# Gathers and scatters of a graph kernel: landing waits taken out, a wait on written descriptors put in

## What was changed

Each indirect transfer now also increments a semaphore (`engine_sem=s_gen`) when its descriptors are written, and each waits before it is issued until the one two places back in POOL's order has done that. Gathers no longer wait for a landing, and the wait for a free place in the ring is made once per group of 4 and not before each transfer. The scatters keep their waits on landings and get the new one as well.

```
+QUEUE = 2
 LAND = 8
-FLIGHT = 3
...
+            issued = itertools.count()
+
+            def queue_free():
+                n = next(issued)
+                if n >= QUEUE:
+                    pool.wait_ge(s_gen, n - QUEUE + 1)
+
             def gather_src(rows, c, e):
                 for r in range(TPC):
                     t = c * TPC + r
-                    if e < RS:
-                        pass
-                    elif e - RS < NCH:
+                    if r == 0 and e >= RS + NCH:
+                        pool.wait_ge(b_t, e - RS - NCH + 1)
+                    elif r == 0 and e >= RS:
                         pool.wait_ge(a_t, e - RS + 1)
-                    else:
-                        pool.wait_ge(b_t, e - RS - NCH + 1)
-                    if e >= FLIGHT:
-                        pool.wait_ge(l_src[(e - FLIGHT) % RS * TPC + r], 16 * ((e - FLIGHT) // RS + 1))
+                    queue_free()
                     nc.gpsimd.indirect_dma_start(
+                        engine_sem=s_gen,
                         out=g_src[:, e % RS, row(r)], out_offset=None, in_=rows,
...
-            def gather_dst(c, e):
+            def gather_dst(c):
                 for r in range(TPC):
                     t = c * TPC + r
-                    if c >= RD:
+                    if r == 0 and c >= RD:
                         pool.wait_ge(e_u, c - RD + 1)
-                    pool.wait_ge(l_src[(e - FLIGHT + 1) % RS * TPC + r], 16 * ((e - FLIGHT + 1) // RS + 1))
+                    queue_free()
                     nc.gpsimd.indirect_dma_start(
+                        engine_sem=s_gen,
                         out=g_dst[:, c % RD, row(r)], out_offset=None, in_=x,
...
             def scatter(rows, c, landed, rows_done):
...
                     if t >= LAND:
                         pool.wait_ge(landed[t % LAND], 16 * (t // LAND))
+                    queue_free()
                     nc.gpsimd.indirect_dma_start(
+                        engine_sem=s_gen,
                         out=rows, out_offset=bass.IndirectOffsetOnAxis(ap=end_i[:, t:t + 1], axis=0),
                         in_=nat[:, t, :], in_offset=None).then_inc(landed[t % LAND], 16)
```

More of the change, by code:

```diff
@@ L3 @@
 from contextlib import ExitStack
+import itertools
 P = 128
@@ L152, in gnn_kernel @@
         s_epsc = sem("s_epsc")
+        s_gen = sem("s_gen")
         s_zero = sem("s_zero")
@@ L292, in _ @@
                     pool.wait_ge(s_prep, 12)
-                    gather_dst(EARLY[c], c)
+                    gather_dst(EARLY[c])
             for c in range(NCH):
@@ L302, in _ @@
             for c in range(RD - SEAM, RD):
-                gather_dst(c, NCH)
+                gather_dst(c)
             for k in range(LAND):
@@ L309, in _ @@
                 if RD <= c + AHEAD < NCH:
-                    gather_dst(c + AHEAD, NCH + c)
+                    gather_dst(c + AHEAD)
             for c in range(NCH):
```

## The computation

```
def conv(X):
    msg = X[src] @ W_msg + edge_attr @ W_edge
    agg = segment_max(msg, dst, N); agg = where(agg == -inf, 0, agg)
    return agg + X @ W_root + b
c1 = leaky_relu(conv(x)); c2 = leaky_relu(conv(c1))
out = layernorm(x + c2)
```

## Baseline

| | |
|---|---|
| median of 3 runs | 1742.61 us (1732.72 to 1745.13) |
| the profiled execution | 1745.07 us, span 1743.2 us |
| PE busy | 1114.6 us (64%) |
| DVE busy | 842.4 us (48%) |
| ACT busy | 683.4 us (39%) |
| POOL busy | 933.7 us (54%) |
| DMA, mean of the span | 143 GB/s |
| chain that ended last | PE 36%, another core or an unknown queue 34%, issue 14%, ACT 11% |

### Profiler output for the unedited kernel

The page is one execution under the profiler, slowest core; times in us unless marked ns, Lnnn a source line. Parts: engine busy times, 40 slices in busy tenths (PEclk is TensorE's granted clock), DMA queues, the critical chain, the costliest instruction groups (busy, mean ns, idle before and its releaser), DMA issues.

```text
span 1743.2 us, 17632 instructions
## 1 busy us (share of the span) xinstructions
PE 1114.6 (64%) x4312; PEld 732.1 (42%) x4312; DVE 842.4 (48%) x1879; ACT 683.4 (39%) x1669; POOL 933.7 (54%) x986
## 2 busy tenths in 40 slices
PE   2574666731487742998776778778776421189994
PEld 1232333310254521665554555555554310166663
DVE  2233344401365622876664566555654210178884
ACT  0233343401254522663443444443443200167664
POOL 7565656666656574004564556565665666613223
PEclk8786778855755555557776887677776565585555
DMA  5575766731687832556433434434433210125652
GB/s 155 165 207 146 204 179 200 226 111 44 222 291 278 298 101 80 181 173 173 116 97 112 106 106 128 116 95 125 121 97 110 62 65 36 53 91 187 198 182 76
DMA packets 105949, 248.96 MB, mean 143 GB/s; under 512 B 26640, under 2 KB 27536, under 8 KB 105848
## 3 DMA queue, kind: packets, MB, share of 16 engines
q1 hardware_dynamic: 67432, 161.21, 30.4%
q0 software_dynamic: 31360, 48.23, 10.9%
q10 hardware_dynamic: 7056, 38.40, 6.0%
HBM read 141.94 MB, written 105.80 MB: 142 GB/s over the span
## 4 chain that ended last, share of the span: by engine, by line
PE 36%; another core or an unknown queue 34%; issue 14%; ACT 11%; DVE 4%; ACTq 0%; POOL 0%; POOLq 0%; DVEq 0%; SPq 0%
PE ps L448 10%; PE ps_z L458 9%; ACT yo L605 4%; PE ps_m L438 3%; PE ps_r L542 3%; PE ps_t L434 2%; PE ps_r L544 2%; PE ps_n L506 2%; PE ps_n L505 2%; PE ps_r L438 2%; ACT c1t L579 1%; ACT yo L588 1%; ACT nat L672 1%; ACT xd L571 1%
## 5 line engine op out<-in xcount | busy, mean ns | idle before, releaser
L458 PEld LDWEIGHTS ps_z<-wr,c1t 97*128 97x128 f32 x1568 | 310.3, 276 | 271.4 <-issue 270.0
L458 PE MATMUL ps_z<-wr,c1t 97*128 97x96 f32 x1568 | 301.8, 358 | 97.0 <-DVE yo L781 61.9
L448 PE MATMUL ps<-xtb,wr 97*96 97x512 f32 x392 | 310.6, 888 | 14.7 <-issue 9.5
L283 POOL DMA_INDIRECT out<-nat,end_i x196 | 187.8, 958 | 213.6 <-POOLq L315 139.8
L261 POOL DMA_INDIRECT g_src<-agg_table,src_i x196 | 186.8, 953 | 180.5 <-PE ps_t L434 121.6
L272 POOL DMA_INDIRECT g_dst<-in_x,own_i x196 | 185.0, 944 | 180.9 <-DVE ps_n L860 132.4
L261 POOL DMA_INDIRECT g_src<-in_x,src_i x196 | 185.5, 947 | 119.3 <-issue 53.4
L283 POOL DMA_INDIRECT agg_table<-nat,end_i x196 | 187.8, 958 | 106.8 <-issue 64.5
L766 DVE SCALAR_TENSOR_TENSOR ps_z<-ps_z,xn 128x384 f32<-128x384 f32 x196 | 109.5, 559 | 267.5 <-ACT yo L588 137.8
L605 ACT ACTIVATE yo<-yo,shift,rstd 128x96 f32<-128x96 f32 x638 | 238.2, 459 | 0.5 <-DVE shift L755 0.5
L438 PE MATMUL ps_m<-xe,wm 128*96 128x512 f32 x196 | 141.5, 810 | 133.1 <-issue 84.3
(11 more groups left out here) (60 smaller groups left out, 1327.6 us busy)
## 6 DMA issues: line engine op xcount, KB each, us to landing
xtb<-in_xt SPq DMA_DIRECT2D x98, 384.0 KB
xn<-in_x SPq DMA_DIRECT2D x97, 384.0 KB
out<-yo SPq DMA_DIRECT2D x97, 384.0 KB
agg_table<-zero ACTq DMA_DIRECT2D x48, 768.0 KB
mask<-mask_row SPq DMA_DIRECT2D x98, 192.0 KB
root_keep<-rt SPq DMA_DIRECT2D x49, 192.0 KB
rt<-root_keep SPq DMA_DIRECT2D x49, 192.0 KB
xe<-in_eat SPq DMA_DIRECT2D x98, 64.0 KB
```

Of the source, the lines that this page charges most:

```text
L283: nc.gpsimd.indirect_dma_start(out=rows, out_offset=bass.IndirectOffsetOnAxis(ap=end_i[:, t:t + 1], axis=0), in_=nat[:, t, :], in_offset=N ...
L448: nc.tensor.matmul(ps_1[0:D, h, :], wr1[:, :], xtb[:, k, half(h)], start=True, stop=True).then_inc(d_1, 1)
L458: last = nc.tensor.matmul(ps_z[:, h, row(j)], c1t[:, q % 2, cols(h * HJ + j)], wr2[:, :], start=True, stop=True)
```

## On the chip

Run time went down by 0.98%.

The change took the median from 1740.54 to 1722.13 us in ten runs each: a ratio of 0.9902, with a 95% interval of 0.9873 to 0.9931. The profiled execution has a span of 1723.9 us. The forecast was 1612 us. The gain of 0.98% lies just within 1%, the outcome to which the forecast gave 0.22.

The account below looks back on a forecast made before the run. No engine was taken to bound the whole kernel; a full POOL queue seemed to hold up the others. Terms 90 + 55 + 5 = 150, less 20 for partial relief: 1742.6 - 130 = 1612 us, range 1480 to 1755.

Parts of the forecast that it names:

- where the time is lost: Whole kernel: other engines stop while POOL issues without a pause; PE busy 19.73 us from 1400 to 1500, DMA share 0.12.
- if a full queue is what holds up the others, it goes: POOL's queue: at most two transfers would stand in it, ending the hold-up of other queues' loads and stores; 150 us summed.
- the rate of one transfer per 1.26 us would stay: POOL's issuing: one transfer can still wait behind the other, so one per 1.26 us should stay.
- What is held up: Other queues' loads and stores, held up by a full POOL queue; ACT once waits 34.18 us for something no instruction released.
- The last stage was to give 90 us: Dense work standing still from 1340 to 1510 us would run beside scatters, saving about 90 of POOL's 139.8 us wait.
- was to give 55 us: Stage S: two stretches, one from 600 to 700 us, lose about 34 us each; about 55 together on the path.
- The landing waits: Gathers' landing waits cost POOL 38.4 us; perhaps 5 come back, since PE's place in the ring ends most groups.
- The way to the other side: POOL's issuing itself stalls others; longer gather runs lose 40 us in stage A: 1783 us; 0.20 for slower by over 1%.

## Review

### Why the prediction was wrong

**The main cause.** While POOL issues scatters 1.26 us apart without a pause, TensorE (PE), VectorE (DVE) and ScalarE (ACT) come to a stop together again and again, for up to 23 us at a time after the change (27 us before), and the change left that spacing as it was. The wait for the transfer two places back holds up no scatter: the transfer takes 0.96 us and the gap is 0.30 us with and without it. The evidence is in the runs that slow the issuing; each ratio is to the kernel before in the same series. With five small fills behind each scatter (1.51 us apart) the kernel took 1527.69 us, a ratio of 0.879; with the wait one place back instead of two (1.76 us) 1616.45 us, 0.927; with a pause of about 2 us after every 8 scatters 1594.04 us, 0.916. With two places back it is 1722.13 us, 0.990. Whether it is the gap itself or the average rate of issue (one scatter per 1.49 to 1.51 us in two of these runs, per 1.42 us after the change in 178 us of the last stage) isn't separated.

**Right: where the time is lost.** The prediction read from the profile that the other engines stand still while POOL scatters (PE 19.73 us busy of 100 at a DMA share of 0.12), and that this is no lack of bandwidth. It also compared 500 to 600 us, where POOL was to pause more, with 600 to 700 us; POOL's busy times (59.38 and 58.98 us) don't show that, but the trace does, with 8 pauses over 0.6 us against one. The stages held what it saw in them: with five fills behind each scatter the kernel was 213 us faster than before.

**Wrong step: if a full queue is what holds up the others, it goes.** The prediction said in one breath that the rate of one transfer per 1.26 us would stay and that the stall would go. The first half was right, and with it the stall stayed. It had taken the number of transfers standing in POOL's queue for the cause, with no row that showed that number. The run with five fills has the next scatter ready behind the one at work, as after the change, and no such standstill in the last stage; the batches of 8 have 0.30 us gaps and the same queue within them, and need only the pause.

**What is held up was misread too.** The prediction took it for the loads and stores of the other queues, from one wait of ACT of 34.18 us that no instruction seemed to end. That wait was for TensorE: the matmuls that it needed end by the profile 29.8 us before ACT starts (their ends are modelled). SyncE's loads moved at once when they were issued, also in a standstill (two of them within 4 us after the change); SyncE issued few because it waited for VectorE.

**The terms of the sum.** The last stage was to give 90 us by running the dense work beside the scatters. It gave 7.3 us (from its first to its last scatter 400.2 before, 392.9 us after), and the joint standstills in it (pauses of at least 4 us in which TensorE, VectorE and ScalarE all stand) stayed, 97.3 and 104.1 us. Stage S, the scatters to the table with the first gathers behind them, was to give 55 us; it gave 7.4 us (448.6 to 441.2 us). With five fills behind each scatter, where the relief did come, the last stage took 295.7 us and S 341.8 us: some 105 and 107 us less than before, so that the 90 was a fair size for it and the 55 half of it. The pauses of POOL's own, in which the others get going, come a little sooner after the change (the first in the last stage 25 us after its first scatter instead of 35), in line with that small gain.

**The landing waits.** They were booked at 38.4 us of POOL's time, of which 5 would come back. With them gone POOL waits 37.1 us under the same label. The "remote" waits were never landings: in the trace of the kernel before, each of the 15 ended with the semaphore that TensorE raises when it has used a place of the ring. With only the waits of the gathers taken out the kernel took 1736.86 us, a ratio of 0.9985 (0.9952 to 1.0018): nothing.

**Where the 1% comes from.** From the added wait on written descriptors: it alone, with all old waits kept, gave 0.993 (0.990 to 0.997). Whether by its depth is open. Six places back gave 0.9945 (0.991 to 0.998), between the ratio without it and that with two places, and the intervals overlap. A likely way, not shown, is that POOL's sequencer, which slows down in a standstill as well, has fewer scatters handed over in advance, so that POOL runs out of them and pauses sooner.

**The way to the other side** was that POOL's issuing itself stalls the others. That mechanism fits the runs best. But the cost it put on stage A (the gathers at the start), 40 us, did not come: without landing waits the gathers there did issue in somewhat longer stretches (22 unbroken ones instead of 26, the longest 40 transfers instead of 32), with joint standstills of 39.8 us instead of 36.8, and the stage took 340.7 us against 341.6 before.

**What stays open** is why 1.26 us starves the others, 1.38 us (one larger fill, ratio 0.983, standstills 107 of 185 us left) does so in part, and 1.51 us does not, and what in the step from TensorE to ScalarE is late. The Trainium skill, page "DMA: Bandwidth & Descriptors", section "SWDGE vs HWDGE vs iDMA", says that the two kinds of queue feed different internal queues of a DMA engine, and that the engine takes turns between them. The traces are in line with it: two loads that SyncE issued in a standstill at 1330.79 and 1331.17 us had moved by 1334.4 us. So for these loads the block sat before their issue and not in that turn-taking. The Trainium skill's page "Perfetto Trace Analysis", section "DMA Instruction — SWDGE (GPSIMD)", says that the profiled end of such an instruction is the moment when its descriptors have been generated. The trace agrees: with the wait one place back POOL's sequencer passes the wait for written descriptors 0.03 us after the profiled end of the scatter at work (1287.08 and 1287.11 us), and the next scatter starts at 1287.88 us.

### What to carry to other kernels

A limit on how much may be queued did little here (1%), since the spacing of the issues stayed as it was: look in the profile at the spacing of the issues, and ask whether the new wait can ever be the last one to end. Where all engines stand still at once, at a low DMA share, while one engine issues indirect transfers back to back, try to space these out: slightly slower issuing (1.51 instead of 1.26 us) took 12% off the time of this kernel. A waiting time labelled by an unknown releaser may belong to any of the waits of that instruction, another engine's included: neither of the two that this prediction built on was a transfer's landing. Before it is booked as a gain, find out which.

### What was not expected of the hardware

- A gap longer by 0.24 us between two scatters (0.54 instead of 0.30 us) ends the standstills of PE, DVE and ACT in the last stage, which had lasted up to 23 us, and raises what SyncE's queue moves in 178 us of it from 30 to 138 GB/s.
- In a standstill an ACT instruction whose only open input came from PE started 22 us after PE's matmuls had ended by the profile, while two loads that SyncE issued in it had moved within 4 us.
- In a standstill steps of POOL's own sequencer take about 0.7 us each, so that POOL comes to run out of scatters; with five fills behind each scatter none did in the last stage.
- Where nothing is held up, PE is busy 100.00 of 100 us beside POOL's scatters 1.51 us apart, at the lower level of its clock (granted 0.50, 1.2 GHz).
